# Splitting every W2 matmul of a graph-network kernel into two of 256 columns

## The chip, the cores and the metric

The kernel runs on one core of a Trainium2 chip. The metric is the device time of one execution in microseconds (us), the median of the runs. The engines are named as in the profile: PE is the matmul engine (TensorE), PEld its weight loads, DVE is VectorE, ACT is ScalarE, POOL is GpSimd and SP issues DMAs.

## What is computed

The input x holds 64 graphs of 128 nodes with 256 features, adj the adjacency of each. After a layer norm and a ReLU, three attention layers follow. The part of the reference that the change touches is the feed-forward block of each layer:

```python
for l in range(attn_w.shape[0]):          # 3 layers
    ...
    agg = jnp.einsum('bij,bjd->bid', attn, x)
    h = layernorm(x + agg, g1[l], beta1[l])
    ff = jax.nn.gelu(h @ W1[l] + b1[l], approximate=False) @ W2[l] + b2[l]
    x = layernorm(h + ff, g2[l], beta2[l])
```

W1 is 256 by 1024 and W2 is 1024 by 256, in float32.

## The kernel before

Four graphs form a group of 4 x 128 = 512 tokens, so there are 16 groups (ITEMS) and 3 layers: 48 steps, one for each pair of layer and group. The loops are `steps(engine, body)`: for each layer a head of unrolled steps, a hardware loop over pairs of steps, and an unrolled tail. Each engine has its own program, written out by hand in the order in which it is to run, and the engines meet in semaphores only.

Within a step the hidden dimension of 1024 is worked in KH = 8 chunks of 128. For each chunk `w1` multiplies the transposed features into one of two PSUM banks U (128 hidden units by 512 tokens), ACT applies Gelu twice (once into G, kept in float32, once into Ghi, rounded to float32r), DVE or POOL subtracts the two into Glo, and LAG = 2 chunks later `w2` multiplies Ghi and Glo into FT. FT has two PSUM banks, one for each half k of the 256 output features, each 128 features by 512 tokens, and sums over all eight chunks.

The weights are split in the same way into a high and a low float32r part, so each product is three matmuls: high by high, low by high, high by low. A chunk has thus six W1 matmuls (two k, three pairs; line 812) and six W2 matmuls (two k, three pairs; line 830), each with a stationary block of 128x128 and a moving operand of 512 tokens. In the profile a matmul call appears as a weight load (PEld) and a matmul (PE).

In between, the PE program of a step has four transposes of the softmax numerators (`transpose_e`, line 780), the four attention products (`aggregate`, line 787, float32 with 256 moving columns, two matmul instructions each), eight transposes of the normalised features (`transpose_h`, line 796) and eight transposes back (`transpose_back`, line 843). The transposes are float32 and have 128 moving columns.

`w2` waits for Gelu and for Glo of its chunk before its first matmul, and in chunk 0 for `ft_read`, with which DVE says that it has read FT of the step before. After the last chunk it tells DVE (`ft0_ready`, `w2_done`), which adds the bias and the residual into rT (line 635).

Of the kernel before, what the change touches and what calls it, by code (L numbers as in the profile page):

```python
# [13 lines left out]
P = 128  # L14
# [9 lines left out]
def gnn_kernel(nc, x, adj, attn_w, attn_b, W1, b1, W2, b2, g1, beta1, g2, beta2, out):  # L24
# [23 lines left out]
    KH = HID // P  # L48
    BANKS = GPI * D // 512
    PER = GPI // BANKS  # L50
# [3 lines left out]
    with ExitStack() as ctx:  # L54
# [3 lines left out]
        def ps(name, shape):  # L58
            return ctx.enter_context(nc.psum_tensor(name, shape, F32))
# [62 lines left out]
        FT = ps("FT", [P, KD, 512])  # L122
# [100 lines left out]
        def after(engine, semaphore, value):  # L223

            if not isinstance(value, int) or value > 0:
                engine.wait_ge(semaphore, value)

        def wait_glo(engine, n, c):

            if c in POOL_CHUNKS:  # L230
                engine.wait_ge(glo_pool, 2 * n + POOL_CHUNKS.index(c) + 1)
            else:
                engine.wait_ge(glo_ready, (KH - 2) * n + c)
# [532 lines left out]
        def _(pe):  # L766
# [49 lines left out]
            def w2(n, l, c, first):  # L816

                m = KH * n + c
                if first:

                    pe.wait_ge(w2_ready, KH * l + (c + 1 if c < KH - LAG - 1 else KH))
                if c == 0:
                    after(pe, ft_read, KD * n)
                pe.wait_ge(gelu_done, 2 * m + 2)
                wait_glo(pe, n, c)
                for k in range(KD):
                    cols = slice(k * P, (k + 1) * P)
                    pairs = ((W2hi, Ghi[c % 4]), (W2lo, Ghi[c % 4]), (W2hi, Glo[c % 4]))
                    for at_, (w, g) in enumerate(pairs):
                        last = nc.tensor.matmul(FT[:, k, :], w[:, c, cols], g[:, :], start=(c == 0 and at_ == 0),  # L830
                                                stop=(c == KH - 1 and at_ == len(pairs) - 1))
                    if c == KH - 1 and k == 0:
                        last.then_inc(ft0_ready, 1)
                last.then_inc(w2_done, 1)
# [20 lines left out]
            def body(l, i, p):  # L855
                n, nxt, far, prev = at(l, i, 0), at(l, i, 1), at(l, i, 2), at(l, i, -1)
                first = isinstance(i, int) and i == 0
                for c in range(KH):
                    w1(n, p, l, c, first)
                    if c == 0 and nxt is not None:  # L860
                        transpose_e(nxt)
                    if c >= LAG:
                        w2(n, l, c - LAG, first)
                    elif prev is not None:
                        w2(prev, layer(l, i, -1), KH - LAG + c, False)
                    if c == 1 and nxt is not None:
                        aggregate(nxt, group(l, i, 1))
                    if c == 2 and prev is not None:
                        transpose_back(prev)
                    if c == 5 and nxt is not None:  # L870
                        transpose_h(nxt)

            steps(pe, body)
            for c in range(KH - LAG, KH):
                w2(STEPS - 1, L - 1, c, False)
# [27 lines left out]
```

## Time and profile before

| | |
|---|---|
| median of 3 runs | 1337.15 us (1336.26 to 1337.32) |
| time of the profiled execution | 1336.94 us |
| its span, first to last instruction | 1335.1 us |
| mean granted TensorE clock | 0.993 |
| PE busy | 1281.5 us (96%), 5960 matmuls |
| PEld busy | 1045.9 us (78%), 5960 loads |
| DVE, ACT, POOL busy | 83%, 74%, 38% |

Three things about reading it. The start of a matmul in the records is measured, its end is modelled, so the duration of one (about 0.4 us for 512 columns) overlaps the next one; how fast PE works is read from start to start. Matmuls of the same kind that follow one another are merged into one row of the timeline with their count. The granted clock 1.0 is 2.4 GHz and 0.5 is 1.2 GHz.

### The profile page before, as it was taken

The numbers are of one execution on the slowest core, as the hardware profiler recorded it, in microseconds if no ns is written. First come the engines' busy times: TensorE is split into PE (matmuls) and PEld (weight loads), VectorE is DVE, ScalarE is ACT, GpSimd is POOL, SyncE is SP. The second block draws the span as 40 slices with busy tenths as digits, with TensorE's granted clock in tenths as the row PEclk, the third lists the DMA queues.
The fourth block names the chain that finished last, engine by engine and source line by source line (L and its number), as shares of the span: only waits on it lengthen the run. The fifth ranks groups of instructions, "written<-read, shape, count | busy, mean of one in ns | idle before, by whom it ended". The sixth has DMA issues, their size and how long they took to land.

```text
span 1335.1 us, 22759 instructions
## 1 busy us (share of the span) xinstructions
PE 1281.5 (96%) x5960; PEld 1045.9 (78%) x5960; DVE 1111.8 (83%) x3060; ACT 982.7 (74%) x1756; POOL 510.2 (38%) x549
## 2 busy tenths in 40 slices
PE   1799999999999989999999999989999999999997
PEld 1588888888888878888888888878888888888885
DVE  6789999999987787887787778778898999899845
ACT  3787888788877876687677767777777678767752
POOL 3334344433523353233332323245344434443342
PEclk9999999999999989999999999999999999999998
DMA  6211111111300011000000000000111111121112
GB/s 182 56 40 33 57 32 39 31 55 32 103 9 9 17 57 39 9 8 16 8 8 8 16 8 9 13 13 9 41 40 47 52 58 39 47 71 39 40 33 79
DMA packets 57090, 50.00 MB, mean 37 GB/s; under 512 B 14160, under 2 KB 50000, under 8 KB 57040
## 3 DMA queue, kind: packets, MB, share of 16 engines
q1 hardware_dynamic: 43792, 37.25, 8.9%
q10 hardware_dynamic: 13248, 12.16, 3.6%
q8 instruction: 22, 0.36, 0.1%
q14 instruction: 28, 0.23, 0.1%
HBM read 40.92 MB, written 8.48 MB: 37 GB/s over the span
## 4 chain that ended last, share of the span: by engine, by line
PE 92%; DVE 3%; ACT 2%; issue 1%; POOL 1%; DMA 0%; ACTq 0%; DVEq 0%; POOLq 0%
PE U L812 39%; PE FT L830 39%; PE T L787 7%; PE T L796 3%; PE F L843 3%; PE T L780 2%; DVE xs L660 1%; ACT e L399 1%; DVE junk L528 0%; ACT r L424 0%; DVE t L583 0%; ACT Ghi L461 0%; ACT L459 0%; ACT L399 0%; POOL W1lo L318 0%
## 5 line engine op out<-in xcount | busy, mean ns | idle before, releaser
L459 ACT ACTIVATE G<-U,b1c 128x512 f32<-128x512 f32 x384 | 265.5, 691 | 307.5 <-PE U L812 301.3
L620 DVE TENSOR_TENSOR Glo<-G,Ghi 128x512 fp32r<-128x512 f32 x288 | 208.8, 726 | 128.8 <-ACT Ghi L461 121.4
L830 PE MATMUL FT<-Ghi,W2hi 128*128 128x512 f32 x768 | 307.6, 401 | 7.2 <-DVE Glo L620 7.2
L830 PE MATMUL FT<-Glo,W2hi 128*128 128x512 f32 x768 | 305.1, 397 | 0.0
L830 PE MATMUL FT<-Ghi,W2lo 128*128 128x512 f32 x768 | 303.9, 396 | 0.0
L461 ACT ACTIVATE Ghi<-U,b1c 128x512 fp32r<-128x512 f32 x384 | 264.3, 688 | 0.0
L812 PE MATMUL U<-Hhi,W1hi 128*128 128x512 f32 x768 | 260.6, 420 | 0.8 <-ACT Ghi L461 0.5
L812 PE MATMUL U<-Hlo,W1hi 128*128 128x512 f32 x768 | 243.7, 398 | 0.0
L812 PE MATMUL U<-Hhi,W1lo 128*128 128x512 f32 x768 | 243.7, 398 | 0.0
L332 POOL TENSOR_TENSOR Hlo<-hT,Hhi 128x512 fp32r<-128x512 f32 x96 | 136.7, 1439 | 142.7 <-ACT Hhi L434 116.3
L830 PEld LDWEIGHTS FT<-Ghi,W2hi 128*128 128x128 f32 x768 | 144.7, 188 | 42.0 <-issue 9.1
L812 PEld LDWEIGHTS U<-Hlo,W1hi 128*128 128x128 f32 x768 | 145.6, 190 | 35.7
L812 PEld LDWEIGHTS U<-Hhi,W1lo 128*128 128x128 f32 x768 | 145.6, 190 | 35.2
L830 PEld LDWEIGHTS FT<-Glo,W2hi 128*128 128x128 f32 x768 | 144.6, 188 | 34.6
L830 PEld LDWEIGHTS FT<-Ghi,W2lo 128*128 128x128 f32 x768 | 144.7, 188 | 33.5
L337 POOL TENSOR_TENSOR Glo<-G,Ghi 128x512 fp32r<-128x512 f32 x96 | 127.6, 1329 | 96.7 <-ACT Ghi L461 96.7
L812 PEld LDWEIGHTS U<-Hhi,W1hi 128*128 128x128 f32 x768 | 138.4, 191 | 27.0 <-issue 1.6
L576 DVE SCALAR_TENSOR_TENSOR t<-t,ssc,masked 128x128 f32<-128x128 f32 x184 | 149.1, 898 | 10.7 <-DVE ssc L564 7.4
L307 POOL TENSOR_TENSOR ve<-mv,epsc 128x4 f32<-128x4 f32 x48 | 12.2, 255 | 374.1 <-DVE mv L614 374.1
L528 DVE SCALAR_TENSOR_TENSOR junk<-xs,aw 128x256 bf16<-128x256 f32 x384 | 140.2, 431 | 1.9 <-ACT xs L390 1.9
L635 DVE SCALAR_TENSOR_TENSOR rT<-FT,b2c,hT 128x512 f32<-128x512 f32 x96 | 67.6, 743 | 49.7 <-PE FT L830 49.7
L399 ACT ACTIVATE e<-t,negm 128x128 f32<-128x128 f32 x192 | 98.6, 516 | 8.0 <-DVE negm L588 7.4
(57 smaller groups left out, 1771.1 us busy)
## 6 DMA issues: line engine op xcount, KB each, us to landing
xin<-in_x_dram SPq DMA_DIRECT2D x32, 512.0 KB, 3.8
t<-sj_dram ACTq DMA_DIRECT2D x46, 256.0 KB, 3.2
out_dram<-xs SPq DMA_DIRECT2D x15, 512.0 KB, 4.6
adjin<-in_adj_dram SPq DMA_DIRECT2D x16, 256.0 KB, 3.7
W1raw<-in_L_gnn_W_dram SPq DMA_DIRECT2D x3, 1024.0 KB, 7.4
W2raw<-in_L_gnn_W_dram SPq DMA_DIRECT2D x3, 1024.0 KB, 10.0
aw<-in_L_gnn_attn_w_dram SPq DMA_DIRECT2D x1, 768.0 KB, 6.6
sj_dram<-sij ACTq DMA_DIRECT2D x46, 2.0 KB, 1.4
```

What stands on the lines that cost most here:

```text
L332: nc.gpsimd.tensor_tensor(Hlo[p][:, k, :], hT[p][:, k, :], Hhi[p][:, k, :].bitcast(F32), ALU.subtract).then_inc(h_lo, 1)
L337: nc.gpsimd.tensor_tensor(Glo[c % 4][:, :], G[:, c % 2, :], Ghi[c % 4][:, :].bitcast(F32), ALU.subtract).then_inc(glo_pool, 1)
L399: nc.scalar.activation(e[:, q, :], t[:, :, q], ACT.Exp, bias=negm[:, q:q + 1], accum_out=den[:, q:q + 1]).then_inc(exp_done, 1)
L459: nc.scalar.activation(G[:, c % 2, :], U[:, c % 2, :], ACT.Gelu, bias=b1c[:, l, c:c + 1]).then_inc(gelu_done, 1)
L461: nc.scalar.activation(Ghi[c % 4][:, :], U[:, c % 2, :], ACT.Gelu, bias=b1c[:, l, c:c + 1]).then_inc(gelu_done, 1)
L528: nc.vector.scalar_tensor_tensor(out=junk[:, k % 2, :], in0=xs[:, g, q, :], scalar=1.0, in1=aw[:, l, a, :], op0=ALU.mult, op1=ALU.mult, ac ...
L576: nc.vector.scalar_tensor_tensor(out=t[:, :, q], in0=rows, scalar=ssc[:, p, q:q + 1], in1=masked[:, g, q, :], op0=ALU.add, op1=ALU.add).th ...
L620: nc.vector.tensor_tensor(Glo[c % 4][:, :], G[:, c % 2, :], Ghi[c % 4][:, :].bitcast(F32), ALU.subtract).then_inc(glo_ready, 1)
L635: nc.vector.scalar_tensor_tensor(out=rT[:, k, :], in0=FT[:, k, :], scalar=b2c[:, l, k:k + 1], in1=hT[p][:, k, :], op0=ALU.add, op1=ALU.add ...
L787: last = nc.tensor.matmul(T[:, q // PER, (q % PER) * D:(q % PER + 1) * D], eT[:, q, :], xs[:, g, q, :], start=True, stop=True, skip_group_ ...
L812: last = nc.tensor.matmul(U[:, c % 2, :], w[:, k, cols], h[:, k, :], start=(at_ == 0), stop=(at_ == len(pairs) - 1))
L830: last = nc.tensor.matmul(FT[:, k, :], w[:, c, cols], g[:, :], start=(c == 0 and at_ == 0), stop=(c == KH - 1 and at_ == len(pairs) - 1))
```

## The change

Each W2 matmul over the 512 tokens becomes two over 256 tokens (BANKS = 2, PER = 2, P = 128), one after the other, with the same stationary block `w[:, c, cols]`, into the two halves of the same PSUM bank. Only the very first half of a bank's sum sets `start`, only the last sets `stop`.

```diff
-                        last = nc.tensor.matmul(FT[:, k, :], w[:, c, cols], g[:, :], start=(c == 0 and at_ == 0),
-                                                stop=(c == KH - 1 and at_ == len(pairs) - 1))
+                        for b in range(BANKS):
+                            toks = slice(b * PER * P, (b + 1) * PER * P)
+                            last = nc.tensor.matmul(FT[:, k, toks], w[:, c, cols], g[:, toks],
+                                                    start=(c == 0 and at_ == 0 and b == 0),
+                                                    stop=(c == KH - 1 and at_ == len(pairs) - 1 and b == BANKS - 1))
```

The programs of DVE, ACT and SP stay the same instruction for instruction. On PE, one call of `w2` in the middle of a step (one chunk, both k; "waits" names the semaphores of a row) stands before as:

```order
L830 MATMUL FT<-Ghi,W2hi 128x512 [waits glo_ready,gelu_done]
L830 MATMUL FT<-Ghi,W2lo 128x512
L830 MATMUL FT<-Glo,W2hi 128x512
L830 MATMUL FT<-Ghi,W2hi 128x512
L830 MATMUL FT<-Ghi,W2lo 128x512
L830 MATMUL FT<-Glo,W2hi 128x512
```

The same call in the PE program of the changed kernel, where the line is 832:

```order
L832 MATMUL FT<-Ghi,W2hi 128x256 [waits glo_ready,gelu_done]
L832 MATMUL FT<-Ghi,W2hi 128x256
L832 MATMUL FT<-Ghi,W2lo 128x256 x2
L832 MATMUL FT<-Glo,W2hi 128x256 x2
L832 MATMUL FT<-Ghi,W2hi 128x256 x2
L832 MATMUL FT<-Ghi,W2lo 128x256 x2
L832 MATMUL FT<-Glo,W2hi 128x256 x2
```

Nothing changes its place: six matmuls of 512 columns became twelve of 256, the wait stays on the first, and the W1 matmuls and transposes around them are as they were.

## Rows read from the trace of the kernel before

**Rows 1.** The page: busy time and instructions of each engine, chain that ended last.
```profile
PE 1281.5 (96%) x5960; PEld 1045.9 (78%) x5960; DVE 1111.8 (83%) x3060; ACT 982.7 (74%) x1756; POOL 510.2 (38%) x549
...
PE 92%; DVE 3%; ACT 2%; issue 1%; POOL 1%; DMA 0%; ACTq 0%; DVEq 0%; POOLq 0%
PE U L812 39%; PE FT L830 39%; PE T L787 7%; PE T L796 3%; PE F L843 3%; PE T L780 2%; DVE xs L660 1%; ACT e L399 1%; DVE junk L528 0%; ACT r L424 0%; DVE t L583 0%; ACT Ghi L461 0%; ACT L459 0%; ACT L399 0%; POOL W1lo L318 0%
```

**Rows 2.** Busy time of each engine in two stretches of one step's length.
```profile
core 0: us, PE busy (x) PEld busy (x) DVE busy (x) ACT busy (x) POOL busy (x), PEclk, DMA share, GB/s
492.00:518.33 26.33, 26.33 (x125) 21.35 (x125) 21.68 (x63) 19.11 (x35) 10.84 (x11) 1.00 0.33 111
808.00:834.33 26.33, 26.33 (x125) 21.59 (x125) 20.72 (x61) 19.64 (x36) 8.45 (x10) 1.00 0.04 11
```

**Rows 3.** Groups of PE matmuls and loads: count | busy us, mean ns | idle before.
```profile
L830 PE MATMUL FT<-Ghi,W2hi 128*128 128x512 f32 x768 | 307.6, 401 | 7.2 <-DVE Glo L620 7.2
L830 PE MATMUL FT<-Glo,W2hi 128*128 128x512 f32 x768 | 305.1, 397 | 0.0
L830 PE MATMUL FT<-Ghi,W2lo 128*128 128x512 f32 x768 | 303.9, 396 | 0.0
...
L830 PEld LDWEIGHTS FT<-Ghi,W2hi 128*128 128x128 f32 x768 | 144.7, 188 | 42.0 <-issue 9.1
...
L787 PE MATMUL T<-xs,eT 128*128 x256 | 60.4, 379 | 0.0
...
L843 PE MATMUL F<-ident,rT 128*128 128x128 f32 x384 | 49.8, 273 | 0.9 <-DVE rT L635 0.9
...
L843 PEld LDWEIGHTS F<-ident,rT 128*128 128x128 f32 x384 | 44.8, 140 | 7.7 <-DVE rT L635 1.3
```

**Rows 4.** Timeline of PE, one W2 chunk: start us, us, what.
```profile
301.30 0.39 PE L830 MATMUL FT<-Ghi,W2hi 128*128 128x512 f32 x1
301.53 0.39 PE L830 MATMUL FT<-Ghi,W2lo 128*128 128x512 f32 x1
...
302.46 0.40 PE L830 MATMUL FT<-Glo,W2hi 128*128 128x512 f32 x1
302.70 0.62 PE L812 MATMUL U<-Hhi,W1hi 128*128 128x512 f32 x2
```

**Rows 5.** Timeline of the weight loads in the same stretch.
```profile
301.30 0.19 PEld L830 LDWEIGHTS FT<-Ghi,W2lo 128*128 128x128 f32 x1
301.53 0.19 PEld L830 LDWEIGHTS FT<-Glo,W2hi 128*128 128x128 f32 x1
```

**Rows 6.** Timeline of PE at the lower clock, start of the second layer.
```profile
472.26 0.77 PE L830 MATMUL FT<-Ghi,W2hi 128*128 128x512 f32 x1 [3.59 <-DVE Glo L620]
472.82 0.63 PE L830 MATMUL FT<-Ghi,W2lo 128*128 128x512 f32 x1
...
474.53 0.63 PE L830 MATMUL FT<-Glo,W2hi 128*128 128x512 f32 x1
474.96 1.05 PE L812 MATMUL U<-Hhi,W1hi 128*128 128x512 f32 x2
```

**Rows 7.** The two stretches at the lower clock: busy times, then PEclk.
```profile
470.70:477.60 6.90, 5.34 (x13) 4.11 (x14) 6.83 (x10) 2.20 (x3) 4.22 (x3) 0.51 0.00 0
...
900.80:904.30 3.50, 3.50 (x10) 2.71 (x9) 3.50 (x4) 1.39 (x2) 2.97 (x2) 0.51 0.00 0
```

**Rows 8.** Timeline of PE: eight attention matmuls, eight transposes, the W1 after them.
```profile
291.69 1.89 PE L787 MATMUL T<-xs,eT 128*128 x8
...
296.21 1.04 PE L843 MATMUL F<-ident,rT 128*128 128x128 f32 x8
297.00 0.71 PE L812 MATMUL U<-Hhi,W1hi 128*128 128x512 f32 x2
297.55 0.63 PE L812 MATMUL U<-Hhi,W1lo 128*128 128x512 f32 x2
```

**Rows 9.** Timeline of the loads of those transposes and the W1 after them.
```profile
295.99 1.02 PEld L843 LDWEIGHTS F<-ident,rT 128*128 128x128 f32 x8
296.98 0.30 PEld L812 LDWEIGHTS U<-Hhi,W1hi 128*128 128x128 f32 x2
```

**Rows 10.** Waits: who waited for whom, us in total, times, longest.
```profile
ACT G L459 <- PE U L812: 301.3, 194, 3.5
...
DVE rT L635 <- PE FT L830: 49.7, 24, 6.2
...
PE FT L830 <- DVE Glo L620: 7.2, 2, 3.6
```

## The prediction, made before the changed kernel ran

> **What bounds the kernel now.** I read the page first. PE is busy 96% of the span and holds 92% of the chain that ended last, half of it W1 and half W2, 39% each [rows 1]. Then I cut two stretches of 26.33 us, the length of a step, out of the middle: PE is busy in all of either, the others 8.5 to 21.7 us [rows 2]. In the waits ACT waits 301 us for W1's result, while PE's matmuls of W2 wait for anybody only 7.2 us, in two places [rows 10]. So a nanosecond more or less on a matmul is a nanosecond of the kernel, almost everywhere.
>
> A busy PE says nothing of the pace, since the records overlap. The pace is in the starts. One W2 chunk starts at 301.30 and the W1 after it at 302.70: 1.40 us for six, or **233.3 ns each** [rows 4]. What is in these 233 ns? At the lower clock, where the profile shows 0.51 [rows 7], five W2 matmuls start between 472.82 and 474.96 [rows 6], which is 428 ns each, and 512 columns at 1.2 GHz are 426.7 ns: one column per cycle and nothing else. At 2.4 GHz the columns take 213.3 ns, so **20.0 ns** of each matmul are not columns. They show only at the higher clock.
>
> Every matmul has a weight load of its own: 768 loads of 188 ns beside 768 matmuls in each W2 group [rows 3], 5960 beside 5960 in all [rows 1]. The load for the next matmul begins when a matmul starts (301.30 and 301.53 in both views [rows 4, 5]), and lies beside it.
>
> **The change part by part.** It removes 768 x 3 = 2304 matmuls of 512 columns and puts 4608 of 256 in their place. The columns stay the same, and so does the arithmetic. What is added is 2304 matmul starts and, if each matmul brings its load as all do now, 2304 loads.
>
> *Columns.* 256 columns at 2.4 GHz are 106.7 ns; two halves are again 213.3. No cost.
>
> *The 20 ns.* No float32r matmul of another length is in the trace, so whether these are paid once per matmul or in proportion to its columns has to be bounded. In proportion, the pair stays at 233.3 ns. Once per matmul, a half takes 126.7 and the pair 253.3, 20.0 more. For "once per matmul" speak the float32 matmuls, which have two lengths in the trace. The attention matmuls: eight rows in 1.89 us, the last 0.379 long [rows 3, 8], so seven starts in 1.51 us, 215.9 ns, where 256 columns at two cycles each would make 213.3: 2.6 ns over. The transposes: (1.04 - 0.273) / 7 = 109.6 ns, where 128 columns at two cycles would make 106.7: 2.9 over [rows 3, 8]. Twice the length, the same surplus: there it is a cost per matmul. What differs for W2 is that a column is taken in every cycle and not in every second, so that less can be made up for while streaming. I take 20.0 ns once per matmul. The other end above: a straight line from 109.6 ns at 128 columns to 233.3 at 512 gives 150.8 at 256, the pair 301.6 (68.3 more); that would be a moving operand which arrives faster than it is used, behind a start that is longer than 20 ns. The other end below: a half could run at the pace of a transpose, which has 256 cycles too, 109.6, the pair 219.2 (14.1 less).
>
> *The loads.* They cost nothing as long as a load fits beside a half. Today 188 ns lie beside 233. A load of 188 ns doesn't fit beside 126.7 if it is taken whole: pairs of 376 ns. But the transposes' loads last 140 ns while their matmuls start every 109.6 [rows 3, 8], so the end of a load is no bar to the next one; and behind the transposes two loads of W1 blocks, float32r like W2's, begin 0.30 - 0.19 = 0.11 us apart [rows 9]. So a load needs some 110 ns, a half gives it 126.7, and I cost it at nothing. The cover has shrunk from 123 ns to 17, and without it the half runs at the pace of the load.
>
> *Starts, waits and the rest.* The wait stays on the first half of a chunk, and the count and place of the signals on the last are as before; ACT and DVE see each FT and each U later by what PE takes longer. They have 4.6 us or more to spare in a step of 26.33 [rows 2], so nothing new is waited for. What is late next if PE slows is ACT's Gelu, which waits for U already.
>
> *The sum.* Of the 2304 pairs, 12 lie in the two stretches at the lower clock, six in each [rows 6, 7]: there 512 columns take no more than their cycles, so I count them at nothing. 2292 x 20.0 ns = 45.8 us. The profiled execution took 1336.94 us, 0.2 under the median: 1336.94 + 45.8 = 1382.8, and beside the median **1383 us**. In a step 48 pairs add 0.96 us: 26.33 becomes 27.29.
>
> **The rivals.** *In proportion.* The moving operand comes in slower than one column per cycle of 2.4 GHz, at 512 / 233.3 = 2.19 per ns, whatever the length; the pair stays at 233.3 and the time at 1337 us. For it: the surplus is there in float32r alone, which takes four bytes per cycle, and vanishes at the lower clock, as a limit on the rate would. Against it: only the argument from the float32 lengths. It decides if a half starts 117 ns after the one before. This is the case on the other side: not slower.
>
> *A small cost.* The rate is limited, and the new starts cost the 2.6 ns that a float32 matmul shows: 2292 x 2.6 = 6.0 us, 1343 us. In the Trainium skill, page "TensorE: Matmul & The Clock Gate", section "Back-to-back issue gap", the spacing of warm matmuls is columns / 2.4 GHz + 2.5 ns; by that rule the split alone would add 2.5 ns per pair. The trace agrees for float32 (215.9) and not for W2 (233.3 where it gives 215.8), so I don't put the sum on it.
>
> *Faster.* The 20 ns belong to matmuls of 512 columns, because a run of 512 four-byte columns outruns what is fetched ahead, and a half is short enough. Then a half runs at a transpose's 109.6 ns: 2292 x 14.1 = 32 us less, 1305 us. By the rule of the Trainium skill's page "TensorE: Matmul & The Clock Gate", section "Back-to-back issue gap", two halves would stand at 218.3 ns, near this. Against it: no sign that a matmul soon after slower traffic is quicker; the second W1 matmul behind the transposes starts at 297.00 + 0.71 - 0.40 = 297.31, the third at 297.55 [rows 8], 0.24 us like all.
>
> *The load or a longer start sets the pace.* If a half is as slow as on the straight line, 2292 x 68.3 = 156.5 us, 1493 us; if each load had to end before the next began, 2292 x 142.7 = 327 us, 1664 us. For it: the recorded 188 ns. Against it: loads 110 ns apart in [rows 9]. It decides when a load needs more than 126.7 ns while a float32r operand streams, which no row shows alone.
>
> **How the numbers follow.** Once per matmul (pairs of 244 to 262 ns, 1361 to 1403 us): 0.44. In proportion (1334.5 to 1340): 0.17. A small cost (1340 to 1361): 0.13. Load or longer start (above 1403): 0.17. Faster: 0.09. The predicted time is that of the likeliest, 1383 us, with its own range of 1361 to 1403. The range that holds 8 in 10 reaches down to the case in proportion and leaves out the faster one, 0.09, and above 1445 us, a pair of 280 ns, about 0.11 of the last: 1334 to 1445. A measurement of this kernel can tell about 0.2%, 2.7 us, from no change. Faster by more than that: 0.09; within it: 0.17; slower: 0.74.
>
> **What would show it.** In the changed profile the three W2 groups should have 1536 matmuls and 1536 loads each; loads of 768 would mean that a block is kept. From the first half of a chunk to the W1 matmul behind it should be 12 x 126.7 = 1.52 us instead of 1.40: 1.40 would be the rival in proportion, 1.32 the faster one, 1.81 the straight line. W1 should stay at 233 ns. A step should take 27.29 us, with PE busy in all of it and ACT's wait for U longer. If loads begin later than the starts of the matmuls before them, or PE shows waits that aren't there now, the load or the queue sets the pace and my step on the loads fails; if chunks of W2 at the lower clock differ from 2.56 us, the columns aren't all there is at that clock.

## The result, and the profile after

| | before | after |
|---|---|---|
| median, same chip | 1336.70 us (1335.73 to 1337.32, 4 runs) | 1350.11 us (1349.44 to 1350.79, 4 runs) |
| span of the profiled execution | 1335.1 us | 1347.6 us |
| PE busy, matmuls | 1281.5 us, 5960 | 1294.4 us, 8264 |

The ratio is 1.0106 (95% interval 1.0094 to 1.0118): the split costs 13.4 us, where the prediction's sum had 45.8. The sign is the forecast one; the time, 1350, falls among those of the rival "a small cost" (1340 to 1361), inside the range of 1334 to 1445 and far from the 1383 taken as likeliest.

The page after, busy time of each engine and the chain that ended last, beside [rows 1]:

```profile
PE 1294.4 (96%) x8264; PEld 1169.5 (87%) x8264; DVE 1110.9 (82%) x3060; ACT 983.7 (73%) x1756; POOL 509.5 (38%) x549
...
PE 93%; DVE 2%; ACT 2%; issue 1%; POOL 1%; DMA 1%; SPq 0%; ACTq 0%; DVEq 0%; POOLq 0%
```

The groups of the page that answer to [rows 3] (count | busy us, mean ns | idle before):

```profile
L832 PE MATMUL FT<-Ghi,W2hi 128*128 128x256 f32 x1536 | 312.7, 284 | 6.8 <-DVE Glo L620 6.8
L832 PE MATMUL FT<-Glo,W2hi 128*128 128x256 f32 x1536 | 309.7, 282 | 0.0
...
L832 PEld LDWEIGHTS FT<-Ghi,W2hi 128*128 128x128 f32 x1536 | 259.2, 189 | 39.0 <-issue 8.0
```

PE is still what bounds the kernel. Both counts doubled, so every half brings a load of its own although its block is the one before; a load still lasts 189 ns, and PE's idle time ahead of W2 is no longer than before. The 284 ns are modelled ends; the pace is in the starts. One W2 chunk of the changed kernel, timeline of PE (start us, us, what), beside [rows 4]:

```profile
302.60 0.40 PE L832 MATMUL FT<-Ghi,W2hi 128*128 128x256 f32 x2
302.84 0.40 PE L832 MATMUL FT<-Ghi,W2lo 128*128 128x256 f32 x2
...
303.80 0.40 PE L832 MATMUL FT<-Glo,W2hi 128*128 128x256 f32 x2
304.04 0.39 PE L812 MATMUL U<-Hhi,W1hi 128*128 128x512 f32 x1
```

304.04 - 302.60 = 1.44 us for twelve halves: **120.0 ns** each, 240.0 a pair, against 233.3 for the whole matmul. A half has 106.7 ns of columns and 13.3 on top, not the 20.0 of a whole. Two stretches of one step's length, beside [rows 2]:

```profile
core 0: us, PE busy (x) PEld busy (x) DVE busy (x) ACT busy (x) POOL busy (x), PEclk, DMA share, GB/s
500.00:526.63 26.63, 26.63 (x174) 24.17 (x173) 20.33 (x61) 19.23 (x36) 8.80 (x10) 1.00 0.24 83
808.00:834.63 26.63, 26.63 (x174) 24.18 (x173) 20.84 (x61) 19.64 (x36) 8.60 (x10) 1.00 0.05 11
```

A step grew from 26.33 to 26.63 us, 0.30 x 48 = 14.4 us, and 2292 pairs x 6.7 ns are 15.4. Over many chunks a pair takes 239.4 ns and a whole 233.4 (means from start to start between 500 and 850 us): 6.0 ns, 13.8 us. The pace of the pairs accounts for the 13.4 us. The waits say the same (engine, what it waited for: us in all, times, longest), beside [rows 10]:

```profile
ACT G L459 <- PE U L812: 313.6, 194, 3.6
...
DVE rT L635 <- PE FT L832: 54.5, 24, 6.4
```

ACT waits 313.6 us for PE instead of 301: the others stand and wait for a slower PE, and none of them became late.

### The profile page after: what moved, and what is told of

It reads as the page before. It is cut to its first block, busy times and chain, and to the rows that moved or that the text cites. A ratio compares the mean times of both kernels' runs of the same rounds, so it can differ in the third digit from the quotient of the medians.

```text
span 1347.6 us, 27367 instructions
## 1 busy us (share of the span) xinstructions
PE 1294.4 (96%) x8264; PEld 1169.5 (87%) x8264; DVE 1110.9 (82%) x3060; ACT 983.7 (73%) x1756; POOL 509.5 (38%) x549
## 4 chain that ended last, share of the span: by engine, by line
PE 93%; DVE 2%; ACT 2%; issue 1%; POOL 1%; DMA 1%; SPq 0%; ACTq 0%; DVEq 0%; POOLq 0%
PE FT L832 40%; PE U L812 39%; PE T L787 6%; PE T L796 3%; PE F L846 3%; PE T L780 2%; DVE xs L660 1%; ACT e L399 1%; DMA ab<-in_L_gnn_attn_b_dram 1%; ACT r L424 0%; DVE junk L528 0%; DVE t L583 0%; ACT Ghi L461 0%; ACT L459 0%; ACT L399 0%
## 5 line engine op out<-in xcount | busy, mean ns | idle before, releaser
L459 ACT ACTIVATE G<-U,b1c 128x512 f32<-128x512 f32 x384 | 265.5, 691 | 319.7 <-PE U L812 313.6
L832 PE MATMUL FT<-Ghi,W2hi 128*128 128x256 f32 x1536 | 312.7, 284 | 6.8 <-DVE Glo L620 6.8
L832 PE MATMUL FT<-Glo,W2hi 128*128 128x256 f32 x1536 | 309.7, 282 | 0.0
L832 PE MATMUL FT<-Ghi,W2lo 128*128 128x256 f32 x1536 | 309.5, 283 | 0.0
L832 PEld LDWEIGHTS FT<-Ghi,W2hi 128*128 128x128 f32 x1536 | 259.2, 189 | 39.0 <-issue 8.0
L832 PEld LDWEIGHTS FT<-Glo,W2hi 128*128 128x128 f32 x1536 | 238.8, 190 | 0.0
L832 PEld LDWEIGHTS FT<-Ghi,W2lo 128*128 128x128 f32 x1536 | 236.1, 188 | 0.0
L576 DVE SCALAR_TENSOR_TENSOR t<-t,ssc,masked 128x128 f32<-128x128 f32 x184 | 138.9, 837 | 10.9 <-DVE ssc L564 7.4
L812 PEld LDWEIGHTS U<-Hhi,W1hi 128*128 128x128 f32 x768 | 121.7, 190 | 3.8 <-issue 1.2
```

Source lines behind the costliest of these rows:

```text
L459: nc.scalar.activation(G[:, c % 2, :], U[:, c % 2, :], ACT.Gelu, bias=b1c[:, l, c:c + 1]).then_inc(gelu_done, 1)
L576: nc.vector.scalar_tensor_tensor(out=t[:, :, q], in0=rows, scalar=ssc[:, p, q:q + 1], in1=masked[:, g, q, :], op0=ALU.add, op1=ALU.add).th ...
L812: last = nc.tensor.matmul(U[:, c % 2, :], w[:, k, cols], h[:, k, :], start=(at_ == 0), stop=(at_ == len(pairs) - 1))
L832: last = nc.tensor.matmul(FT[:, k, toks], w[:, c, cols], g[:, toks], start=(c == 0 and at_ == 0 and b == 0), stop=(c == KH - 1 and at_ == ...
```

## The experiments

What had to be told apart is why a half pays 13.3 ns where a whole pays 20.0. The theories, by the letters that the expectations use:

- A: 0.443 ns a column and 6.7 ns a matmul, whatever the block (a line through 233.3 at 512 and 120.0 at 256). A': the same, and the surplus belongs to float32r's operand of four bytes.
- B: a new block costs 20 ns, a repeated one only 6.7.
- C: a half is held by its load, which takes 120 ns.
- D: the surplus comes from elsewhere, the other engines at work above all.
- E: the place of the moving operand in SBUF, whether it begins on a multiple of 64 bytes. G: its place against that of the block loaded beside it.
- F: adding up into one PSUM bank. H: some other work of this kernel.

**The halves outside.** The two halves no longer follow one another; each matmul has another block than the one before.

```diff
-                    for at_, (w, g) in enumerate(pairs):
-                        for b in range(BANKS):
+                    for b in range(BANKS):
+                        toks = slice(b * PER * P, (b + 1) * PER * P)
+                        for at_, (w, g) in enumerate(pairs):
```

> The two halves are moved outside the three pairs: half 0 of all three pairs, then half 1 of all three, so that no matmul has the stationary block of the one before it; counts and columns are those of the changed kernel. Theory A (a float32r matmul costs 0.443 ns per column and 6.7 ns per matmul, whatever its block): starts every 120.0 ns as in the changed kernel, 1350 us. Theory B (a new block costs 20 ns, a repeated one only 6.7, so that a pair with one block is 126.7 + 113.3 = 240): all blocks are new, 126.7 ns per half, 1337 + 2292 x 20.0 ns = 1383 us. Theory C (a half goes at the pace of the weight load beside it, 120 ns, and would else be 116.7): 1350 us as well.

1349.78 us, 1.0105 (1.0088 to 1.0122) times the 1335.80 of before. Its timeline of PE, one chunk:

```profile
302.85 0.28 PE L832 MATMUL FT<-Ghi,W2hi 128*128 128x256 f32 x1
302.96 0.28 PE L832 MATMUL FT<-Ghi,W2lo 128*128 128x256 f32 x1
...
304.16 0.28 PE L832 MATMUL FT<-Glo,W2hi 128*128 128x256 f32 x1
304.28 0.40 PE L812 MATMUL U<-Hhi,W1hi 128*128 128x512 f32 x1
```

1.43 us for twelve, 119 ns each. A repeated block brings no discount: B falls.

**Other cuts.** The same 512 columns in pieces of 320 and 192, of 384 and 128, and four of 128:

```diff
+CUTS = ((0, 320), (320, 512))
...
-                        for b in range(BANKS):
-                            toks = slice(b * PER * P, (b + 1) * PER * P)
+                        for b, (t0, t1) in enumerate(CUTS):
+                            toks = slice(t0, t1)
```

> W2's 512 columns in pieces of 320 and 192. Theory A: from the start of a 320 to the next 320 x 0.4427 + 6.7 = 148.3 ns; the 192 would be 91.7 but has a load beside it that needs about 110, so 110; together 258.3, which is 25.0 more than 233.3: 1337 + 2292 x 25.0 ns = 1394 us. Theory C: 320 in proportion, 145.8 ns, and the 192 at the load's 120: 265.8, 1411 us. If loads need no more than 92 ns, both pieces are free of them: A gives 240.0 and 1352 us.

> W2's 512 columns in pieces of 384 and 128. Theory A: 176.7 ns for the 384, and for the 128 the load's 110 (63.3 without it), together 286.7: 1337 + 2292 x 53.4 ns = 1459 us. Theory C: 175.0 and 120, together 295.0: 1478 us. A piece of 128 that takes the same as the piece of 192 of the other kernel shows that the load sets it.

> W2's 512 columns in four pieces of 128. If a weight load of a float32r block needs 110 ns from one to the next (theory A with the load as a floor): 440 ns for the four, 1337 + 2292 x 206.7 ns = 1811 us. With loads of 120 ns (theory C): 480 ns, 1902 us. Without any floor (A alone): 253.3 ns, 1383 us. If loads follow one another whole, 188 ns each: 752 ns, 2526 us.

Measured against the same 1335.80: 1389.88 us, 1.0406 (1.0385 to 1.0427); 1446.93, 1.0833 (1.0812 to 1.0855); 1811.94, 1.3566 (1.3539 to 1.3593). The PE timeline of four pieces of 128, then its loads:

```profile
301.38 0.61 PE L833 MATMUL FT<-Ghi,W2lo 128*128 128x128 f32 x4
301.83 0.61 PE L833 MATMUL FT<-Glo,W2hi 128*128 128x128 f32 x4
```

```profile
301.32 0.53 PEld L833 LDWEIGHTS FT<-Ghi,W2lo 128*128 128x128 f32 x4
301.77 0.53 PEld L833 LDWEIGHTS FT<-Glo,W2hi 128*128 128x128 f32 x4
```

Matmuls and loads alike come every 0.45 / 4 = 0.112 us, whatever 128 columns would take (53.3 ns): here the load sets the pace. With 320 and 192, loads (start us, us, what; two per row) show the same floor:

```profile
304.14 0.30 PEld L833 LDWEIGHTS FT<-Ghi,W2lo 128*128 128x128 f32 x2
304.40 0.30 PEld L833 LDWEIGHTS FT<-Glo,W2hi 128*128 128x128 f32 x2
```

The second load of a row begins 0.30 - 0.19 = 0.11 us after the first, a pair takes 0.26, where 512 columns and twice 13 ns would be 0.24. By the starts of the matmuls a piece of 192 takes 0.09 us, its columns and 9 ns, and the piece of 320 behind it 0.17 instead of the 0.15 that it takes in the run of PE alone further on (146.5 ns). The load of the 320 begins with the piece of 192 and has had only 0.09 us of its 0.11 when the turn of the 320 comes; that may be the lost 0.02 us. The load needs 108 to 112 ns and a half of 256 takes 120.0: C falls, and the prediction's estimate of 110 ns for a load holds. The line A with that floor gives the three times to within 1%; of the 12 us by which 384 and 128 stayed under it, 2.9 are the waits for Glo at the starts of the layers, 4.3 us in all instead of 7.2, which a slower PE fills.

**Twice the dose.** W1's matmuls are split in the same way, 4608 pairs instead of 2304.

```diff
-                    last = nc.tensor.matmul(U[:, c % 2, :], w[:, k, cols], h[:, k, :],
-                                            start=(at_ == 0), stop=(at_ == len(pairs) - 1))
+                    for b in range(BANKS):
+                        toks = slice(b * PER * P, (b + 1) * PER * P)
+                        last = nc.tensor.matmul(U[:, c % 2, toks], w[:, k, cols], h[:, k, toks],
+                                                start=(at_ == 0 and b == 0),
+                                                stop=(at_ == len(pairs) - 1 and b == BANKS - 1))
```

> W1's matmuls are split into halves of 256 as well, so 4608 matmuls are split instead of 2304, into another PSUM tile and with another moving operand. Theory A (6.7 ns per matmul start, wherever it is): the loss doubles, 2 x 13.4 us, 1336 + 27 = 1363 us. If the loss belongs to W2's place in the kernel (its operands, its bank, its waits): 1350 us plus little. If the loss is what an engine other than PE can't follow: more than double.

1361.96 us against 1335.81, 1.0195 (1.0178 to 1.0212): 26.2 us, twice 13.4 to within 3%. The price is that of a pair, not of W2's place in the program.

**Another type.** Ghi, Glo and W2's two parts are kept in bfloat16, once with whole matmuls and once with halves; W2's product then has a lower precision.

```diff
-        W2hi = sb("W2hi", [P, KH, D], F32R)
+        W2hi = sb("W2hi", [P, KH, D], BF16)
...
-        Ghi = [sb(f"Ghi{b}", [P, TOK], F32R) for b in range(4)]
+        Ghi = [sb(f"Ghi{b}", [P, TOK], BF16) for b in range(4)]
```

> The kernel before, whole W2 matmuls of 512 columns, with W2's high and low parts and Gelu's high and low parts held in bfloat16 instead of float32r, so that W2's product is of lower precision; everything else is as before. Theory A', that what a float32r matmul takes beyond its columns belongs to the four-byte operand taken once per cycle: W2's matmuls start every 216 ns like the float32 ones, 17 ns less: 1336 - 2292 x 17 ns = 1297 us. Rival D, that every matmul of this kernel pays it, whatever its operand (a queue, the PSUM bank, other engines at work beside it): 233 ns, 1336 us.

> The changed kernel with W2's parts in bfloat16 in the same way (lower precision of W2's product), so halves of 256 columns. Theory A': a half is 106.7 ns of columns plus the 2.5 that a float32 matmul shows, 109.2, unless a load needs more: the split costs 2.5 x 2292 = 6 us over the whole matmuls in bfloat16, 1303 us. Rival D: 120 ns per half and a loss of 13 us over the whole ones.

Whole 1313.55 us, 0.9834 (0.9817 to 0.9850); halves 1316.31, 0.9855 (0.9839 to 0.9871). The PE timeline of the whole ones:

```profile
600.67 0.38 PE L830 MATMUL FT<-Ghi,W2lo 128*128 128x512 bf16 x1
600.88 0.38 PE L830 MATMUL FT<-Glo,W2hi 128*128 128x512 bf16 x1
...
601.53 0.38 PE L830 MATMUL FT<-Glo,W2hi 128*128 128x512 bf16 x1
```

601.53 - 600.67 is 0.86 us for four: 215 ns instead of 233.3, as A' has it: the surplus is float32r's (the block changed its type with the moving operand, so which of the two brings it is not told apart). Of the gain of 2292 x 17.5 ns = 40 us only 22 arrived: in layer 0 a step takes 26.22 us against 25.75 in layer 1, since PE is now early and waits for DVE's Glo (six waits of 11.2 us in all, where before there were two of 7.2). In layer 1 too only 0.58 of the 0.84 us arrive that 48 x 17.5 ns make. Splitting costs 2.8 us here, half of the 5.7 that a second start of 2.5 ns would make; the slack in that wait may have taken up the rest.

**The pace alone.** A kernel in which PE runs 48 matmuls of each length and type back to back, each with a new block and the other engines idle; then float32r again with ACT, DVE and POOL streaming. Nothing of the network is computed and x is copied to the output, so its total time says nothing.

```diff
+            def run(w, m, n, reps):
+                for r in range(reps):
+                    c = r % 8
+                    last = nc.tensor.matmul(U[:, r % 2, 0:n], w[:, r % 2, c * P:(c + 1) * P], m[:, r % 2, 0:n],
+                                            start=True, stop=True)
```

> None of the graph network: x is copied to the output, and PE runs 48 matmuls in a row of each of 512, 448, 384, 320, 256, 192 and 128 columns, first in float32r and then in bfloat16 while no other engine works, then float32r once more while ACT, DVE and POOL stream other float32 tiles through SBUF; every matmul has another block than the one before. Theory A: float32r starts every 0.443 ns x columns + 6.7: 233, 205, 177, 148, 120, and about 110 for 192 and 128, where the load sets it; the same with the other engines at work; bfloat16 216, 189, 163, 136, 109, with two-byte loads perhaps less than 110 below. Rival D, the other engines' traffic makes the surplus: alone 216 and 109 in float32r too, and 233 and 120 only in the last part.

Windows from the first start of one series to the first of the next, so length / 48 is the pace: float32r of 512, 256 and 192 columns, bfloat16 of 512 (47 of its records are there and its length is of 47) and 256, then float32r of 256 with the other engines at work:

```profile
core 0: us, PE busy (x) PEld busy (x) DVE busy (x) ACT busy (x) POOL busy (x), PEclk, DMA share, GB/s
49.71:60.59 10.88, 10.88 (x50) 9.01 (x49) 0.00 (x0) 0.00 (x0) 0.00 (x0) 1.00 0.55 181
85.67:91.42 5.75, 5.75 (x50) 5.75 (x49) 0.00 (x0) 0.00 (x0) 0.00 (x0) 1.00 0.00 0
91.42:96.78 5.36, 5.36 (x51) 5.36 (x49) 0.00 (x0) 0.00 (x0) 0.00 (x0) 1.00 0.01 3
102.33:112.47 10.14, 10.14 (x47) 4.60 (x47) 0.00 (x0) 0.00 (x0) 0.00 (x0) 1.00 0.00 0
135.87:141.11 5.24, 5.24 (x50) 4.69 (x48) 0.00 (x0) 0.00 (x0) 0.00 (x0) 1.00 0.01 3
194.69:200.45 5.76, 5.76 (x50) 5.76 (x49) 5.76 (x5) 5.76 (x12) 5.76 (x4) 1.00 0.01 3
```

bfloat16 takes 215.8 and 109.2 ns: columns and 2.5, at either length. float32r takes 119.8 for a half, the kernel's figure, with the others idle or at work (120.0), so D falls. At 192 columns it stands at its floor of about 111. But a whole float32r matmul takes 226.7 here and not 233.3: two such halves would cost 13 ns and not 6.7. Something else than the length is in the 233.3: where the operand lies, the adding up in one bank, or the kernel's other work.

**The place of the operand.** An unused tile of 32 bytes a partition ahead of everything that W1 and W2 stream puts their operands on multiples of 64 bytes: with whole matmuls, with halves, and (behind Hlo) for W2's operand alone.

```diff
+        pad = sb("pad", [P, 8])
         hT = [sb(f"hT{b}", [P, KD, TOK]) for b in range(2)]
```

> The kernel before with one unused tile of 32 bytes ahead of hT, so that the moving operands of W1 and W2 (Hhi, Hlo, Ghi, Glo), which begin 32 bytes behind a multiple of 64 in SBUF, begin on one. Theory E: of the 20 ns that a whole matmul takes beyond its columns, 13.3 are per matmul and 6.7 come from this place in SBUF, as the matmuls of 512 columns in the run without other engines start every 226.7 ns from a tile on a multiple of 64; W1 and W2 then start every 226.7 ns and a step is 0.64 us shorter: 1336 - 4592 x 6.67 ns = 1305 us, up to 1312 if DVE binds the steps of the first layer. Rival F: the 6.7 ns come from adding up in one bank, which that run didn't do: no change, 233.3 ns and 1336 us.

> The changed kernel with the same unused tile. Theory E: halves start every 120.0 ns wherever the operand begins, W1 every 226.7: 1350 - 2292 x 6.67 ns = 1335 us, and the split costs 2292 x 13.3 = 30.6 us over the aligned whole matmuls. Rival F: no change, 1350 us.

> The kernel before with the unused tile between Hlo and G, so that W2's moving operands begin on a multiple of 64 and W1's don't. Theory E: W2 226.7 ns, W1 233.3: half the gain, 1321 us. Rival F: 1336 us.

In this order, against 1335.85 us: 1334.95, 0.9990 (0.9981 to 0.9999); 1345.78, 1.0074 (1.0060 to 1.0088); 1335.15, 0.9992 (0.9983 to 1.0001). E fails: a whole matmul still takes 232.7 ns, not 226.7. The price of the split reads 10.8 us instead of 13.4, but that isn't clear of the noise of the medians, and by the paces (table below) a pair costs 5.7 ns instead of 6.0; a half takes 119.2.

PE alone again, with the operand moved by some bytes, and with results added up in one bank:

> None of the graph network: x is copied to the output, and PE alone runs 48 float32r matmuls in a row of each kind: 512 columns from a tile on a multiple of 64 bytes and 32, 16, 48, 4 and 64 bytes behind it, each with start and stop into alternating banks; then 512 columns at 0 and 32 bytes added up in one bank; then 448, 384, 320, 256 and 192 columns at 0 and 32 bytes. Theory E: 226.7 ns at 0 and 64 bytes and 233.3 at the others, adding up or not; 256 columns 120.0 at both. Rival F: 226.7 at every place without, 233.3 with adding up in one bank.

Windows of 48 whole float32r matmuls: operand 32, 16 and 4 bytes on, and 32 bytes on while adding up in one bank:

```profile
core 0: us, PE busy (x) PEld busy (x) ACT busy (x) POOL busy (x), PEclk, DMA share, GB/s
58.25:69.44 11.19, 11.19 (x50) 9.01 (x48) 0.00 (x0) 0.00 (x0) 1.00 0.00 0
69.44:80.36 10.92, 10.92 (x50) 8.99 (x48) 0.00 (x0) 0.00 (x0) 1.00 0.00 0
91.36:102.80 11.44, 11.44 (x50) 9.11 (x48) 0.00 (x0) 0.00 (x0) 1.00 0.00 0
125.11:136.30 11.19, 11.19 (x50) 9.02 (x48) 0.00 (x0) 0.00 (x0) 1.00 0.00 0
```

233.1, 227.5, 238.3 and 233.1 ns: with the operand moved the pace differs by up to 11 ns, and adding up changes nothing at 32 bytes and 1 ns at 0 (230.8 to 231.8), so F falls. At 0 and 64 bytes, which E had at 226.7, it took 230.8 and 233.0. And PE alone with W2's own sequence at W2's own addresses, moved in 18 steps whole and 4 in halves:

> None of the graph network: x is copied to the output, and PE alone runs W2's sequence (eight chunks, two k, three pairs, summed in two banks) with W2 and the moving operands at the very addresses that they have in the kernel; then with the moving operands moved on by 8 to 1024 bytes; then in halves of 256 columns at four of these places. Theory G (the whole matmul's surplus is 13.3 ns plus up to some 12 that hang on where its operand lies against the block that is loaded beside it; a half pays 12 to 13.3 anywhere): 233.3 ns at the kernel's place, 226 to 240 at the others, 227 in the best, and 119 to 120 for halves at all of them. Rival H (the 6.7 ns come from the kernel's other engines or its waits): 226.7 ns at the kernel's own place too, with PE alone.

Windows: 48 whole ones at the kernel's place, 16 bytes on, 144 bytes on; then 96 halves at the kernel's place and 16 bytes on:

```profile
core 0: us, PE busy (x) PEld busy (x) ACT busy (x) POOL busy (x), PEclk, DMA share, GB/s
53.00:64.20 11.20, 11.20 (x50) 9.01 (x48) 0.00 (x0) 0.00 (x0) 1.00 0.32 107
75.40:86.54 11.14, 11.14 (x50) 9.01 (x48) 0.00 (x0) 0.00 (x0) 1.00 0.00 0
187.33:198.21 10.88, 10.88 (x49) 9.01 (x48) 0.00 (x0) 0.00 (x0) 1.00 0.00 0
254.00:265.52 11.52, 11.52 (x97) 11.51 (x96) 0.00 (x0) 0.00 (x0) 1.00 0.01 1
265.52:276.40 10.88, 10.88 (x98) 10.88 (x97) 0.00 (x0) 0.00 (x0) 1.00 0.01 2
```

At the kernel's addresses PE alone gives the kernel's two figures, **233.3 and 120.0**: they need no other engine and no other work (H falls). Moved, a whole takes 226.7 to 234.3 and a half 113.3 to 120.0, and not together: 16 bytes on, the pair (226.7) is cheaper than the whole (232.1), where G had 119 to 120 for a half at every place. Each place was run once, right behind another, so a state that one series leaves to the next is not told apart from the place.

**Other places in the kernel.** Hhi, Hlo, Ghi and Glo as slices of one tile, 16 bytes on, or 144 bytes on with an unused tile ahead; G lies behind it then. Each with whole matmuls and with halves.

```diff
+        mv = sb("mv", [P, 4 * KD * TOK + 8 * TOK + 8], F32R)
+        H4 = mv[:, 4:4 + 4 * KD * TOK].rearrange("p (b k t) -> p b k t", b=4, k=KD)
+        G8 = mv[:, 4 + 4 * KD * TOK:4 + 4 * KD * TOK + 8 * TOK].rearrange("p (b t) -> p b t", b=8)
...
+        Ghi = [G8[:, b, :] for b in range(4)]
+        Glo = [G8[:, 4 + b, :] for b in range(4)]
```

> The kernel before, whole matmuls, with the moving operands of W1 and W2 in one tile and moved on by 144 bytes (Ghi and Glo also 4096 bytes back, G behind them). Theory G (place against the block): 512 columns start every 226.7 ns as in the run of PE alone at this place, a step is 96 x 6.67 ns = 0.64 us shorter: 1335.5 - 4592 x 6.67 ns = 1305 us, up to 1312 where DVE binds. Rival: the kernel's other work undoes it: 1335 us.

> The changed kernel, halves, at the same place, 144 bytes on. Theory G with 120.0 ns for a half: the split costs 2292 x 13.3 ns = 30.6 us over the whole matmuls at this place, 1305 + 31 = 1336 us. With 113.3 ns, as halves took 16 bytes on with PE alone: no cost, 1305 us.

> Whole matmuls with the moving operands 16 bytes on. Theory G: 231.1 ns as with PE alone, 1335.5 - 4592 x 2.2 = 1325 us.

> Halves with the moving operands 16 bytes on. Theory G: 113.3 ns per half, 226.7 per pair against 231.1 for the whole: the same split now gains 2292 x 4.4 = 10 us over the whole matmuls at this place, 1315 us, and is faster than the kernel before by 20. Rival (a half takes 120 ns in this kernel wherever its operand lies): 1325 + 2292 x 8.9 = 1345 us.

| place | whole, us | in halves, us | split, us | W2 whole, ns | W2 pair, ns | W1, ns |
|---|---|---|---|---|---|---|
| the kernel's | 1336.70 | 1350.11 | +13.4 | 233.4 | 239.4 | 233.5, 234.0 |
| 32 bytes on | 1334.95 | 1345.78 | +10.8 | 232.7 | 238.4 | 232.5, 233.1 |
| one tile, 16 bytes on | 1329.14 | 1333.88 | +4.7 | 229.0 | 234.0 | 229.0, 230.5 |
| one tile, 144 bytes on | 1342.14 | 1335.53 | **-6.6** | 234.9 | 234.6 | 234.7, 232.5 |

The ns are means from start to start between 500 and 850 us of each trace (some 600 matmuls of W1, as many wholes or twice as many halves; gaps off by over a tenth left out); W1's two figures are beside whole and beside halved W2. Against the kernel before (1335.77 us beside them) the four last kernels stand at 0.9944 (0.9928 to 0.9960) and 0.9984 (0.9975 to 0.9993) for 16 bytes, 1.0046 (1.0032 to 1.0060) and 0.9998 (0.9989 to 1.0008) for 144.

At 144 bytes the same edit makes the kernel faster. Of the 6.6 us the W2 pairs give only 2292 x 0.3 ns = 0.7 us: there the split is free. The rest is W1, whose matmuls nobody touched: 2304 x 2.2 ns = 5.1 us. PE timelines of the same W1 chunk at 144 bytes, beside whole and then beside halved W2 (the operands' name is now mv):

```profile
608.90 0.63 PE L816 MATMUL U<-mv,W1hi 128*128 128x512 f32 x2
...
610.30 0.60 PE L784 MATMUL T<-ident,e 128*128 128x128 f32 x4
```

```profile
606.17 0.61 PE L816 MATMUL U<-mv,W1hi 128*128 128x512 f32 x2
...
607.53 0.60 PE L784 MATMUL T<-ident,e 128*128 128x128 f32 x4
```

1.40 / 6 = 233.3 ns against 1.36 / 6 = 226.7, with the same tiles at the same addresses; this chunk is among the cheapest beside halved W2, the means of all are 234.7 and 232.5. So the place isn't all. Nor is the order of PE's program: in the whole kernel at 144 bytes one W1 chunk, from its first row to the W2 behind it, two steps apart:

```profile
573.16 0.61 PE L816 MATMUL U<-mv,W1hi 128*128 128x512 f32 x2
...
574.52 0.39 PE L834 MATMUL FT<-mv,W2hi 128*128 128x512 f32 x1
```

```profile
625.98 0.62 PE L816 MATMUL U<-mv,W1hi 128*128 128x512 f32 x2
...
627.39 0.40 PE L834 MATMUL FT<-mv,W2hi 128*128 128x512 f32 x1
```

1.36 against 1.41 us, 226.7 and 235 ns each, with the same tiles and addresses and the same order of instructions in front. Between 500 and 850 us of that trace most chunks, of W1 and W2 alike, run at 233.3 or 237.2 ns and a few at 226.7, mostly several in a row at one pace. Something beside place and order counts; whether it is a state of PE or what the other engines do at that moment is not shown. Two of my expectations fell with this: 144 bytes, best with PE alone (226.7), takes 234.9 in the kernel (where Ghi and Glo also lie 4096 bytes back and W1 runs in between), and the signs of the split at 16 and 144 bytes came out the other way round.

Whole matmuls 16 bytes on are the version that beats both kernels, 1329.14 us. Its PE timeline shows why it isn't more:

```profile
311.36 0.50 PE L833 MATMUL FT<-mv,W2hi 128*128 128x512 f32 x1 [0.60 <-DVE mv L623]
311.70 0.39 PE L833 MATMUL FT<-mv,W2lo 128*128 128x512 f32 x1
```

By the paces, which are layer 1's, it should gain 2292 x 4.4 + 2304 x 4.5 ns = 20.5 us; it gains 6.6. A layer-1 step takes 25.96 us, 0.37 under before. In layer 0, where DVE has more to do (25.1 us busy in a step of 26.49), PE now catches up with Glo and waits 0.60 us for it: there DVE is late next, if PE gets faster. In layer 2 the matmuls run at about 230 ns again, the first W2 matmul of some chunks starts up to 0.1 us late, and a step takes 26.24 us; what it waits for there is not shown. So the +4.7 us of the split at 16 bytes is not its price in PE's time, which by the paces is 2292 x 5.0 + 2304 x 1.5 ns = 14.9 us: the whole version had not got its full gain.

## Why the prediction was wrong

**Right.** PE bounds the kernel, and at the kernel's place each nanosecond of a W2 pair is one of the kernel (13.8 us by the pace, 13.4 measured, 26.2 at twice the dose). Every half brings a load. A load needs about 110 ns (112 measured where it sets the pace), so it hides under a half. No wait was added. At the lower clock the split costs nothing: from 475.86 to 477.99 us ten halves start 213 ns apart, 256 columns at 1.2 GHz:

```profile
475.86 0.63 PE L832 MATMUL FT<-Ghi,W2lo 128*128 128x256 f32 x2
...
477.99 0.63 PE L812 MATMUL U<-Hhi,W1hi 128*128 128x512 f32 x1
```

**Wrong: "the 20 ns", once per matmul.** The term of the sum was 20.0 ns a pair; it measured 6.0 over many chunks, 6.7 in the one shown. The step read one number at one length and one place (233.3 - 213.3) and gave it a nature, once per matmul, by analogy with float32 matmuls, whose surplus is the same at two lengths. I had written the difference down myself, that float32r takes a column in every cycle, and then didn't let it weigh. A half pays 13 ns at the kernel's place.

**What stands in its place.** Neither "once per matmul" nor "in proportion" holds by itself. The surplus is float32r's, and at one length it takes several values: 13 to 25 ns for 512 columns, 7 to 13 for 256 with PE alone. The price of the split is the difference between two halves' surplus and a whole's, and it changed with the layout: +6.0 ns a pair at the kernel's, nothing at 144 bytes. That the time fell inside the stated range is owed to the range's width, which took in the rivals, and not to the mechanism that gave 1383. Thus the rival "a small cost" had the time but neither its size (2.6 ns a pair) nor its mechanism. Its partner "faster" came true nowhere: no half of float32r went under 113.3 ns. The step "W1 should stay at 233 ns" holds at the kernel's place (233.5 and 234.0) and not at 144 bytes (234.7 and 232.5).

The Trainium skill, page "TensorE: Matmul & The Clock Gate", section "Back-to-back issue gap", gives columns / 2.4 GHz + 2.5 ns as the gap of a warm matmul by itself, and about 131 ns at 512 columns for a stream of loads and matmuls. The streams of PE alone agree with the first to 0.1 ns for bfloat16 (215.8 at 512, 109.2 at 256) and differ for float32r (226.7 to 238.3, and 113.3 to 120.0); none comes near the second.

**Open.** What sets a surplus out of these values. It differs with the layout of the tiles (four kernels, and PE alone with the operand moved by four to 144 bytes), but also at one place within one kernel (226.7 and 235 ns for the same W1 chunk at 144 bytes); a distance that is good with PE alone is bad in the kernel. Whether the place counts by itself or against that of the block loaded beside it (G) was not isolated: no run moved the blocks alone.

## What to carry to other kernels

A surplus per matmul that was read at one length and one place says little about another: before charging it to a split, run that length alone, at the kernel's own addresses, which here gave both figures (233.3 and 120.0) exactly. For another place only the kernel itself tells: 144 bytes on, PE alone had 226.7 and the kernel 234.9. In this kernel, bound by float32r matmuls, the layout of the tiles in SBUF was worth as much as how the operand is cut (1329 to 1342 us for the same instructions), and it can be tried by moving a tile some bytes. And short float32r pieces run at the pace of their loads, about 110 ns each: measured at 192 and 128 columns, and by the 13 ns of a half an estimate of some 230 columns is where that begins.

## What was not expected of the hardware

- Whole float32r matmuls of 512 columns take 226.7 to 238.3 ns in series that differ in the operand's place, by steps as small as 4 bytes (238.3); halves 113.3 to 120.0. Within one kernel the same chunk at the same addresses took 226.7 and 235 ns a matmul.
- A matmul with the block of the one before still loads it, and neither gains nor loses by it (119 ns with another block, 120 with the same).
- The load of a float32r block can't come faster than every 108 to 112 ns, though its record lasts 189; bfloat16 matmuls of 128 columns with a new block each start every 55.8 ns.
